# A four-layer kernel: later projections behind the expert blocks, values reordered on the chip, and the third layer's projection ahead of its router

## The chip, the cores and the metric

The kernel runs on 1 core of one Trainium2 chip. The metric is the device time in microseconds of one execution; three executions of the kernel before took 1887.08, 1878.66 and 1885.67 us, median 1885.67. TensorE is called PE, VectorE DVE, ScalarE ACT, GpSimd POOL and SyncE SP in the rows; SP issues most DMAs, and POOL issues the indirect ones, which scatter or gather rows by an index.

## The reference

2048 tokens (2 sequences of 1024) of width 128 pass four layers. Each layer normalises its input x to xn, computes an attention-like branch and an expert branch from xn, and adds both to x. The two layers that the change touches are the first and the third.

First layer. The branch is a mixing across heads, token by token: q = xn Wq + bq; a latent of width 32 (xn Wdown + bdown) is projected up (Wup, bup) to keys k and values v; q and k are rotated (rope); each token has 16 heads of dimension 8, and `att = softmax(q k^T / sqrt(8))` is a 16 x 16 matrix per token, head against head; the output is `att v`, then Wout, bout. The experts: 8 of them, hidden 344, the best 2 per token, `silu(x Wg) * (x Wu)` and then Wd, weighed by a softmax of the two logits.

Third layer. The branch is causal attention with 16 heads of dimension 8 whose softmax runs over the queries (axis 2), so that each key's column is normalised. The experts: 32, hidden 96, the best 4 per token by a sigmoid score plus bias.

The second layer (a selective scan, and experts with a fixed capacity) and the fourth (a dilated attention, and 32 small experts) are the same in both kernels.

## The kernel before, in words

The work is a sequence of blocks of code, one after another: all engines meet at the end of each. Within a block each engine runs its own instructions in the order written, and waits on semaphores. A tile is 128 tokens; there are 16.

Routing (`route_to_slots`, lines 1888 to 2043): PE computes the logits, DVE the best experts and a slot for each (token, choice) in a table of rows sorted by expert, padded to blocks of 128 rows of one expert: 40 blocks in the first layer, 96 in the third. Beside this SP fills the table in DRAM with zeros (line 1943: 5 and 12 DMAs of 512 KB) and prefetches weights. In the third layer POOL clears there the four tiles Q and K of the attention (line 1951).

First layer, `mix_and_experts` (line 2185 on, with `head_mixing` for the mixing). POOL first scatters the 32 (tile, choice) groups of rows into the table (line 2251); SP then loads rows from it, four blocks at a time, four such loads ahead. The mixing runs over the tiles t = 0 to 15 with steps at staggered distances, and the 40 blocks are spread over the tiles t = 4 to 12, four or five to a tile, at five places (`blocks_at(t, place)`). In tiles 4 to 12 POOL does the rotation and the weighing, otherwise DVE.

A block n on PE (`work`): turn the hidden rows a (L2297), up projection of block n+1 (L2289, L2290), down projection (L2307); after the second block of four, turn the next rows (L2279). On ACT: copy the turned hidden rows (L2361), silu of block n+1 (L2352), after the fourth block the output copy (L2368). On DVE: multiply silu and up projection (L2399) for block n+1, after the second of four copy the turned rows (L2405).

The mixing of a tile: `latent` on PE (L314 latent, L315 queries) waits until the bias add of the tile before has read its PSUM banks; `copy_latent` on ACT (L335); `project` on PE (L319, keys and values from the latent); `add_bias` on DVE (L395, L396); rotation (L361 to L365); `scores` (L408), `sum_scores` (L414), `subtract_top` (L419, L423) on DVE; `exp` on ACT (L341, with a load of its function table, as silu needs another); `weigh` (L380), which multiplies the 16 x 16 probabilities with the values by dimension; `sum_weighed` (L428 to L434), `normalise` (L442) on DVE; `turn` and `out` on PE (L326, L330), each copied out by ACT. In the values each head's 8 dimensions lie together, and the weighing reads them with the head as the last index, in steps of 8 elements. In PE's and ACT's order of tile t, `latent(t+2)` stands ahead of the tile's first block and `project(t+2)` behind it.

After the last block POOL gathers the 32 groups of result rows (line 2263); DVE adds them to x (L2450) when all are there.

Third layer (`layer2`, as layers count from 0): the router; then `project_qkv` (V, then Q and K in four chunks, each split into three bf16 parts and stored to DRAM by SP, L501; when all are stored SP loads the first heads, L468), in which POOL scatters the first 44 of 64 groups of rows into the table; then the attention over the first sequence (`column_softmax_attention`, part 0: 32 steps, in each of which POOL divides values, L621, and in the first 20 scatters one more group); then `block_experts`; then the second sequence's attention, in whose steps POOL gathers two groups of results each (L2708).

Of the kernel before, what the change touches and what calls it, by code (L numbers as in the profile page):

```python
# [24 lines left out]
P = 128  # L25
# [221 lines left out]
def head_mixing(nc, g, s, weights, first, late):  # L247
# [8 lines left out]
    lat = s.sb("lat", [32, 2, P])  # L256
    proj = s.sb("proj", [P, 3, 5, P])
# [50 lines left out]


# [81 lines left out]
    def add_bias(dve, t):  # L391
# [4 lines left out]
        nc.vector.tensor_tensor(proj[:, t % 3, 2:5, :], ps[:, KB, 0:384].rearrange("p (a n) -> p a n", a=3), bias[:, 2:5, :],  # L396
# [51 lines left out]
    m.copy_latent, m.exp, m.copy_turned, m.copy_out = copy_latent, exp, copy_turned, copy_out  # L448
    m.rotate, m.weigh, m.weigh_vector = rotate_pool, weigh_pool, weigh_vector
# [22 lines left out]
def project_qkv(nc, g, qk, Vp, Q, K, landed, qscale, send):  # L472
# [5 lines left out]
    with s.ctx:  # L478
# [5 lines left out]
        vproduct = s.sem("v_product")  # L484
        maskd = s.sem("qk_mask_copied")
# [10 lines left out]
        def _(sp):  # L496
# [7 lines left out]
            for e in range(2):  # L504
                stage_heads(sp, nc, qk, Q[e], K[e], e, landed[e])

        @block.gpsimd
        def _(pool):
            send(pool)
# [1378 lines left out]
def route_to_slots(nc, g, layer, r, experts, top, kind, blocks, dispatch, prefetch, clear):  # L1888
# [8 lines left out]
    with s.ctx:  # L1897
        wr, br = g.wr[layer], g.br[layer]
        iota, token, tri, ones, restart = g.iota, g.token, g.tri, g.ones, g.restart[:, 0:E, :]
        zero_rows = s.sb("zero_rows", [P, FILL])  # L1900
# [26 lines left out]
        tiles_cleared = s.sem("rs_tiles_cleared")  # L1927
# [10 lines left out]
        @block.sync  # L1938
        def _(sp):
            sp.wait_ge(zeroed, 1)  # L1940
            table = dispatch[0:blocks * P, :].rearrange("(p i) d -> p (i d)", p=P)
            for a in range(0, blocks * D, FILL):
                sp.dma_start(table[:, a:a + FILL], zero_rows[:]).then_inc(r.cleared, 16)
            prefetch(sp)
            sp.wait_ge(r.cleared, 16 * (blocks * D // FILL))

        @block.gpsimd
        def _(pool):
            nc.gpsimd.memset(zero_rows[:], 0.0).then_inc(zeroed, 1)
            for t in clear:  # L1950
                nc.gpsimd.memset(t[:], 0.0).then_inc(tiles_cleared, 1)
            pool.wait_ge(tiles_cleared, len(clear))
# [232 lines left out]
def mix_and_experts(nc, g, r, mixing, w, wd, wloaded, hidden, experts, blocks, dispatch, results, sent, got, back):  # L2185
# [11 lines left out]
    GROUP = 8  # L2197
    PLACES, FIRST, LAST = 5, 4, 13
    with s.ctx:
# [6 lines left out]
        yo = s.sb("yo", [P, 2, 4, D])  # L2206
        xl = [s.sem(f"me_rows_loaded{e}") for e in range(SLOTS)]
# [18 lines left out]
        def _(sp):  # L2226
# [4 lines left out]
            for q in range(SLOTS):  # L2231
                sp.dma_start(xb[:, q], rows(dispatch, q)).then_inc(xl[q], 16)
            for q in range(QUADS):
# [5 lines left out]
            for e in range(2):  # L2239
                sp.wait_ge(ystored[e], 16 * QUADS // 2)  # L2240

# [25 lines left out]
        def _(pe):  # L2267
# [79 lines left out]
        def _(act):  # L2347
# [25 lines left out]
            for t in range(TILES + 3):  # L2373
                if 3 <= t:
                    mix.copy_turned(act, t - 3)
                if t + 2 < TILES:
                    mix.copy_latent(act, t + 2)
# [4 lines left out]
                for place in range(1, 4):  # L2382
# [8 lines left out]
        def _(dve):  # L2391
# [24 lines left out]

            dve.wait_ge(mix.loaded, mix.all_loaded)
            mix.add_bias(dve, 0)
# [170 lines left out]
def layer0(nc, g, A, scratch):  # L2589
# [6 lines left out]
    with s.ctx:  # L2596
# [19 lines left out]
        def load_weights(sp):  # L2616
# [6 lines left out]
        route_to_slots(nc, g, 0, r, EXPERTS, TOP, "softmax", BLOCKS0, dispatch, load_weights, ())  # L2623
        mix_and_experts(nc, g, r, mixing, w, wd, (wloaded, 2 + len(pieces)), HIDDEN, EXPERTS, BLOCKS0, dispatch, results,
                        g.rows0_sent, g.rows0_back, back)
# [6 lines left out]
def layer2(nc, g, A, scratch):  # L2632
# [5 lines left out]
    with s.ctx:  # L2638
# [7 lines left out]
        EARLY = 44  # L2646
# [10 lines left out]
        def send_early(pool):  # L2657
            send(pool, 0, EARLY)

        def send_late(pool, step):  # L2660
# [3 lines left out]
            elif EARLY + step < MOVES:  # L2664
                send(pool, EARLY + step, EARLY + step + 1)

        ss = open_scope(nc, g)
        with ss.ctx:
# [7 lines left out]
            with sw.ctx:  # L2676
# [4 lines left out]
                def load_weights(sp):  # L2681
# [176 lines left out]
```

## Time and profile before

| | us |
|---|---|
| median of three executions | 1885.67 |
| the profiled execution | 1877.85 |
| its span, first to last instruction | 1876.1 |
| PE busy | 1310.1 (70%) |
| DVE busy | 1209.7 (64%) |
| ACT busy | 773.1 (41%) |
| POOL busy | 520.3 (28%) |
| PE's granted clock, mean | 0.900 of full speed |

Busy shares are means over stages with different limits. The chain that ended last covers only the last few microseconds on the page, so the stages have to be read one by one: the first layer runs from the start to 366.9 us (blocks of experts from 120 to 297), the second to 788, the third from 788 to 1276, the fourth from there. A row of a timeline gives the start, the duration, the engine, the line and operation, output and inputs, and in brackets how long the engine was idle before it and what ended that.

### The profile page before, as it was taken

The numbers are of one execution on the slowest core, as the hardware profiler recorded it, in microseconds if no ns is written. First come the engines' busy times: TensorE is split into PE (matmuls) and PEld (weight loads), VectorE is DVE, ScalarE is ACT, GpSimd is POOL, SyncE is SP. The second block draws the span as 40 slices with busy tenths as digits, with TensorE's granted clock in tenths as the row PEclk, the third lists the DMA queues.
The fourth block names the chain that finished last, engine by engine and source line by source line (L and its number), as shares of the span: only waits on it lengthen the run. The fifth ranks groups of instructions, "written<-read, shape, count | busy, mean of one in ns | idle before, by whom it ended". The sixth has DMA issues, their size and how long they took to land. (4 is left out here: it accounts for less than half of the span.)

```text
span 1876.1 us, 29817 instructions
## 1 busy us (share of the span) xinstructions
PE 1310.1 (70%) x9133; PEld 722.0 (38%) x9162; DVE 1209.7 (64%) x2849; ACT 773.1 (41%) x1812; POOL 520.3 (28%) x432
## 2 busy tenths in 40 slices
PE   2357874158666556532585887766999999998897
PEld 2135552133442222230121772223555555565433
DVE  4676668633359999873675447767666666666523
ACT  0014442011323323202686238853666666666332
POOL 0644437421046766337330004641000000000000
PEclk9998896569889989956898999978999999999998
DMA  5111001120451211075112442211100000000100
GB/s 185 46 45 35 23 17 30 27 73 13 143 171 68 78 68 66 12 238 146 42 35 41 134 125 55 54 27 48 28 19 27 23 15 27 24 18 24 40 1 23
DMA packets 105243, 108.48 MB, mean 58 GB/s; under 512 B 16007, under 2 KB 85159, under 8 KB 104423
## 3 DMA queue, kind: packets, MB, share of 16 engines
q1 hardware_dynamic: 97991, 92.76, 16.5%
q0 software_dynamic: 7168, 14.69, 2.7%
q8 instruction: 41, 0.67, 0.2%
q14 instruction: 43, 0.35, 0.1%
HBM read 67.42 MB, written 31.59 MB: 53 GB/s over the span
## 5 line engine op out<-in xcount | busy, mean ns | idle before, releaser
L725 DVE TENSOR_REDUCE negmax<-ps 128x1 f32<-128x1024 f32 (+7 forms) x256 | 183.8, 749 | 88.2 <-PE ps L648 60.1
L691 ACT ACTIVATE probs<-ps,negmax 128x1024 f32<-128x1024 f32 (+7 forms) x256 | 187.4, 739 | 34.2 <-DVE negmax L725 33.4
L1758 ACT ACTIVATE probs<-masked,negmax 128x256 f32<-128x256 f32 (+1 forms) x256 | 143.9, 562 | 135.3 <-DVE negmax L1824 130.1
L1260 POOL TENSOR_TENSOR drive<-du,b_spread 128x1024 f32<-128x1024 f32 x64 | 150.3, 2353 | 174.3 <-DMA b_spread<-b_rows 107.1
L1210 PE MATMUL ps<-read,ident 128*128 128x512 f32 x256 | 128.2, 625 | 51.1 <-DVE read L1286 51.1
L648 PE MATMUL ps<-Q,K 128*128 128x512 bf16 (+3 forms) x361 | 107.6, 354 | 80.5 <-ACT probs L691 45.4
L1282 DVE TENSOR_TENSOR_SCAN state<-ps,drive 128x1024 f32<-128x1024 f32 x64 | 146.3, 2286 | 5.4 <-POOL drive L1260 5.4
L1686 PE MATMUL ps<-ident,probs 128*128 128x128 f32 x640 | 121.3, 288 | 31.0 <-ACT farT L1766 30.4
L1245 ACT ACTIVATE ps<-delta,A 128x1024 f32<-128x1024 f32 x64 | 71.5, 1118 | 163.8 <-DVE state L1282 163.8
L788 POOL MEMSET combT<- 128x2048 bf16 x1 | 1.8, 1804 | 457.3 <-POOLq L1566 457.3
L1824 DVE CUSTOM_DVE_ANT_0 masked<-ps,mask 128x256 f32<-128x256 f32 (+1 forms) x256 | 122.0, 477 | 1.2 <-PE ps L1673 1.2
L1843 DVE COPY ownT<-ps 128x128 f32<-128x128 f32 x256 | 73.6, 288 | 70.6 <-PE ps L1686 67.9
L1686 PEld LDWEIGHTS ps<-ident,probs 128*128 128x128 f32 x640 | 67.4, 141 | 119.1 <-DVE probs L1838 62.8
L648 PEld LDWEIGHTS ps<-Q,K 128*128 128x128 bf16 x384 | 37.1, 101 | 189.9 <-ACT probs L691 130.9
L1838 DVE TENSOR_SCALAR probs<-probs,inv 128x256 f32<-128x256 f32 (+1 forms) x256 | 98.6, 385 | 4.6
L1210 PEld LDWEIGHTS ps<-read,ident 128*128 128x128 f32 x256 | 47.3, 196 | 115.4 <-DVE read L1286 78.5
L662 PE MATMUL ps<-probs,vdiv 128*32 128x512 f32 (+3 forms) x768 | 85.8, 520 | 4.1 <-POOL vdiv L621 4.0
L1766 ACT COPY farT<-ps 128x128 f32<-128x128 f32 (+1 forms) x256 | 78.5, 306 | 21.2 <-PE ps L1686 19.8
L1831 DVE RECIPROCAL inv<-total 128x1 f32<-128x1 f32 x256 | 41.4, 162 | 68.0 <-PE ps L1673 67.5
L1286 DVE TENSOR_TENSOR read<-state,ps 128x1024 f32<-128x1024 f32 x64 | 78.1, 1221 | 5.0
L380 POOL TENSOR_TENSOR weighed<-prob,proj 128x2048 f32<-128x2048 f32 x9 | 48.7, 5413 | 104.7 <-ACT prob L341 104.7
L1653 PE MATMUL ps<-xnT_by_residue,w 128*128 128x512 f32 x128 | 72.8, 655 | 4.7 <-DVE xnT_by_residue L1866 4.7
(316 smaller groups left out, 2855.8 us busy)
## 6 DMA issues: line engine op xcount, KB each, us to landing
b_spread<-b_rows SPq DMA_DIRECT2D x32, 512.0 KB, 3.6
dispatch<-zero_rows SPq DMA_DIRECT2D x17, 512.0 KB, 4.9
xb<-dispatch SPq DMA_DIRECT2D x34, 256.0 KB, 3.2
results<-yo SPq DMA_DIRECT2D x34, 256.0 KB, 2.4
w<-in_L_w SPq DMA_DIRECT2D x32, 256.0 KB, 3.7
VR<-V SPq DMA_DIRECT2D x256, 32.0 KB, 1.9
qk_parts<-parts SPq DMA_DIRECT2D x8, 384.0 KB, 2.8
Q<-qk_parts SPq DMA_DIRECT2D x48, 64.0 KB
```

Of the source, the lines that this page charges most:

```text
L648: mm = nc.tensor.matmul(ps[:, bank + half, a % CH:CH], K[e][:, h, jt * P:(jt + 1) * P], Q[e][:, h, a:b], start=True, stop=not diag)
L662: mm = nc.tensor.matmul(ps[32 * h:32 * h + 32, AV + half, a % CH:CH], vdiv[:, jt % 2, h, :], probs[:, jt % GROUPS * QUAD + h, a:b], start= ...
L691: nc.scalar.activation(probs[:, u % PR, jt * P:T], src, ACT.Exp, bias=negmax[:, u % PR:u % PR + 1], accum_out=total[:, u % PR:u % PR + 1]) ...
L725: nc.vector.tensor_reduce(negmax[:, u % PR:u % PR + 1], src, AX.X, ALU.max, negate=True).then_inc(mx, 1)
L1210: mm = nc.tensor.matmul(ps[:, Y + 2 * k + half, :], g.ident[:], read[:, e, k, half * CH:(half + 1) * CH], start=False, stop=False, skip_gr ...
L1260: nc.gpsimd.tensor_tensor(drive[:, n % 2, k, :], t.du[:, k, b * T:(b + 1) * T], bsp[:, n % RING, :], ALU.mult).then_inc(drived, 1)
L1282: nc.vector.tensor_tensor_scan(state[:, k, :], wide(DB), drive[:, e, k, :], 0.0, ALU.mult, ALU.add).then_inc(scand, 1)
L1686: mm = nc.tensor.transpose(ps[:, bank, at * P:(at + 1) * P], probs[qt % 2][h][:, k * P:(k + 1) * P], g.ident[:])
L1758: nc.scalar.activation(probs[qt % 2][h][:, 0:m], masked[h][:, 0:m], ACT.Exp, bias=negmax[:, u:u + 1], scale=-1.0, accum_out=total[:, u:u + ...
L1766: nc.scalar.copy(farT[h][:, c0:c1, :, qt, :], src).then_inc(ev_act, 1)
L1824: nc.vector.tensor_tensor_reduce(masked[h][:, 0:m], ps[:, h, 0:m], mask[:, qt, 0:m], 1.0, 3.0e38, ALU.add, ALU.min, accum_out=negmax[:, u: ...
L1838: nc.vector.tensor_scalar(p[:, 0:m], p[:, 0:m], inv[:, u:u + 1], None, ALU.mult).then_inc(divd, 1)
```

## The change

Four edits, in three functions of the first layer's and two of the third layer's path:

- In the first layer's tiles, PE's and ACT's order is now: turn, first block, out, second block, latent, third block, project, fourth and fifth block. It was: turn, latent, first block, project, out, the other blocks.
- The values' columns of Wup and of the bias are copied into an order by dimension on DVE at the start (four copies, `by_dimension`; PE's first up projection waits for them), so that the weighing reads the values with unit step.
- The zero fill of the third layer's table (12 DMAs) moves from its router into the first layer's `mix_and_experts`, behind SP's first row loads; a DVE memset makes the zeros.
- In the third layer the projection runs ahead of the router; SP's first head loads move into the router, the clearing of Q and K from the router into the projection, and all 64 scatters into the first attention half, two a step.

```diff
     def project(pe, t):
         pe.wait_ge(latc, t + 1)
-        nc.tensor.matmul(ps[:, KB, 0:384], lat[:, t % 2, :], wup[:].rearrange("p a n -> p (a n)"),
+        pe.wait_ge(reordered, 4)
+        nc.tensor.matmul(ps[:, KB, 0:384], lat[:, t % 2, :], wkv[:].rearrange("p a n -> p (a n)"),
                          start=True, stop=True).then_inc(projd, 1)
...
+    def by_dimension(dve):
+
+        dve.wait_ge(loaded, ALL)
+        turned_over = lambda a: a.rearrange("p (h d) -> p d h", d=HD)
+        nc.vector.tensor_copy(wkv[:, 0:2, :], wup[:, 0:2, :]).then_inc(reordered, 1)
+        nc.vector.tensor_copy(wkv[:, 2, :].rearrange("p (d h) -> p d h", h=HEADS), turned_over(wup[:, 2, :])).then_inc(reordered, 1)
+        nc.vector.tensor_copy(bkv[:, 0:2, :], bias[:, 2:4, :]).then_inc(reordered, 1)
+        nc.vector.tensor_copy(bkv[:, 2, :].rearrange("p (d h) -> p d h", h=HEADS), turned_over(bias[:, 4, :])).then_inc(reordered, 1)
+        dve.wait_ge(reordered, 4)
...
-        v = proj[:, t % 3, 4, :].rearrange("p (g d) -> p d g", d=HD)[:, None, :, :].to_broadcast([P, HEADS, HD, HEADS])
+        v = proj[:, t % 3, 4, :].rearrange("p (d g) -> p d g", g=HEADS)[:, None, :, :].to_broadcast([P, HEADS, HD, HEADS])
...
             for q in range(SLOTS):
                 sp.dma_start(xb[:, q], rows(dispatch, q)).then_inc(xl[q], 16)
+            sp.wait_ge(zeroed, 1)
+            for a in range(0, clear.shape[1], FILL):
+                sp.dma_start(clear[:, a:a + FILL], zero_rows[:]).then_inc(cleared, 16)
...
                 if 3 <= t:
                     mix.turn(pe, t - 3)
+                for n in blocks_at(t, 0):
+                    work(n)
+                if 3 <= t:
+                    mix.out(pe, t - 3)
+                for n in blocks_at(t, 1):
+                    work(n)
                 if t + 2 < TILES:
                     mix.latent(pe, t + 2)
-                for n in blocks_at(t, 0):
+                for n in blocks_at(t, 2):
                     work(n)
                 if t + 2 < TILES:
                     mix.project(pe, t + 2)
-                if 3 <= t:
-                    mix.out(pe, t - 3)
-                for place in range(1, PLACES):
+                for place in range(3, PLACES):
                     for n in blocks_at(t, place):
                         work(n)
...
-            elif EARLY + step < MOVES:
-                send(pool, EARLY + step, EARLY + step + 1)
+            else:
+                send(pool, 2 * step, 2 * step + 2)
...
-                route_to_slots(nc, g, 2, r, EXPERTS, TOP, "sigmoid", BLOCKS2, dispatch, load_weights, (*Q, *K))
-                project_qkv(nc, g, scratch["qk"], Vp, Q, K, landed, float(HD) ** -0.5, send_early)
-                column_softmax_attention(nc, g, scratch["qk"], Vp, Q, K, landed, outT, 0, send_late, weights_loaded)
+                project_qkv(nc, g, scratch["qk"], Vp, Q, K, float(HD) ** -0.5)
+                route_to_slots(nc, g, 2, r, EXPERTS, TOP, "sigmoid", BLOCKS2, None, load_heads_and_weights)
+                column_softmax_attention(nc, g, scratch["qk"], Vp, Q, K, landed, outT, 0, send_at, weights_loaded)
```

## Rows read from the trace of the kernel before

**Rows 1.** Busy time by stretch: window, its length, each engine, clock, DMA share, GB/s

```profile
57.50:120.10 62.60, 21.72 (x40) 7.95 (x40) 55.70 (x66) 4.49 (x13) 47.56 (x33) 1.00 0.14 45
120.10:296.70 176.60, 137.77 (x641) 98.06 (x641) 107.21 (x141) 76.77 (x143) 70.16 (x54) 0.91 0.09 25
...
802.40:839.60 37.20, 8.23 (x35) 7.12 (x36) 28.88 (x81) 2.17 (x3) 14.79 (x5) 0.50 0.90 296
839.60:901.40 61.80, 18.39 (x48) 8.81 (x48) 19.51 (x29) 9.77 (x16) 44.08 (x44) 0.58 0.43 123
901.40:1029.60 128.20, 93.45 (x693) 29.75 (x704) 92.66 (x160) 103.16 (x261) 29.51 (x57) 0.91 0.16 36
1127.60:1258.10 130.50, 95.66 (x692) 30.08 (x704) 92.89 (x160) 103.42 (x261) 71.30 (x101) 0.89 0.19 47
```

**Rows 2.** Groups by line on DVE, first layer: count, busy us, mean ns, idle before

```profile
L408 DVE TENSOR_TENSOR prod<-qk 128x2048 f32<-128x2048 f32 x16 | 37.1, 2317 | 0.0
...
L380 DVE TENSOR_TENSOR weighed<-prob,proj 128x2048 f32<-128x2048 f32 x7 | 26.8, 3831 | 0.5 <-ACT prob L341 0.5
L2399 DVE TENSOR_TENSOR a<-act_g,ps 128x344 f32<-128x344 f32 x40 | 20.4, 509 | 55.9 <-PE ps L2290 53.4 <-issue 2.5
```

**Rows 3.** Timeline of all engines over one tile boundary in the first layer

```profile
164.38 0.51 DVE L2399 TENSOR_TENSOR a<-act_g,ps 128x344 f32<-128x344 f32 x1 [1.01 <-PE ps L2290]
...
166.95 0.42 ACT L341 ACTIVATE prob<-less 128x256 f32<-128x256 f32 x1
...
167.90 0.55 DVE L396 TENSOR_TENSOR proj<-ps,bias 128x384 f32<-128x384 f32 x1
...
168.50 0.64 PE L314 MATMUL ps<-xnT,wdown 128*32 128x128 f32 x2 [3.38 <-DVE proj L396]
...
170.08 0.85 PE L2297 MATMUL ps<-ident,a 128*128 128x128 f32 x3
...
170.97 0.48 ACT L2361 COPY aT<-ps 128x384 f32<-128x384 f32 x1 [1.43 <-PE ps L2297]
...
171.46 1.28 ACT L2352 ACT_TABLE_LOAD   x1
...
172.76 0.46 ACT L2352 ACTIVATE act_g<-ps 128x344 f32<-128x344 f32 x1
...
173.05 0.91 PE L319 MATMUL ps<-wup,lat 32*128 32x384 f32 x2
...
173.30 0.51 DVE L2399 TENSOR_TENSOR a<-act_g,ps 128x344 f32<-128x344 f32 x1 [4.86 <-PE ps L2290]
```

**Rows 4.** Timeline of SP's issues and of POOL at the third layer's projection

```profile
874.45 2.04 SPq L468 DMA_DIRECT2D Q<-qk_parts  x6
...
896.51 0.97 POOL L2654 DMA_INDIRECT dispatch<-xn,slot  x1 [0.30 <-issue]
```

**Rows 5.** Timeline of ACT at the end of the two attention halves

```profile
1021.05 1.01 ACT L701 COPY outT<-ps 128x1024 f32<-128x1024 f32 x1 [1.08 <-PE ps L662]
1029.63 1.28 ACT L2158 ACT_TABLE_LOAD   x1 [7.57 <-PEq L570]
...
1251.30 1.01 ACT L701 COPY outT<-ps 128x1024 f32<-128x1024 f32 x1 [2.83 <-PE ps L662]
```

**Rows 6.** Timeline of POOL and DVE after the last expert block

```profile
309.10 0.94 POOL L2263 DMA_INDIRECT back<-results,slot  x1 [0.30 <-issue]
310.14 3.83 DVE L380 TENSOR_TENSOR weighed<-prob,proj 128x2048 f32<-128x2048 f32 x1
310.35 4.45 POOL L2263 DMA_INDIRECT back<-results,slot  x1 [0.30 <-issue]
```

**Rows 7.** Timeline of DVE: waits in the first, second and last tile with blocks

```profile
124.15 0.69 DVE L2405 COPY xT<-ps 128x512 f32<-128x512 f32 x1 [3.14 <-PE ps L2279]
...
152.94 0.51 DVE L2399 TENSOR_TENSOR a<-act_g,ps 128x344 f32<-128x344 f32 x1 [4.85 <-PE ps L2290]
...
285.71 0.51 DVE L2399 TENSOR_TENSOR a<-act_g,ps 128x344 f32<-128x344 f32 x1 [4.86 <-PE ps L2290]
```

More of the change, by code:

```diff
@@ L256, in head_mixing @@
     lat = s.sb("lat", [32, 2, P])
+    wkv = s.sb("wkv", [32, 3, P])
+    bkv = s.sb("bkv", [P, 3, P])
+    reordered = s.sem("hm_values_reordered")
     proj = s.sb("proj", [P, 3, 5, P])
@@ L395, in add_bias @@
         nc.vector.tensor_tensor(proj[:, t % 3, 0:2, :], ps[:, QB, 0:256].rearrange("p (a n) -> p a n", a=2), bias[:, 0:2, :], ALU.add)
-        nc.vector.tensor_tensor(proj[:, t % 3, 2:5, :], ps[:, KB, 0:384].rearrange("p (a n) -> p a n", a=3), bias[:, 2:5, :],
+        nc.vector.tensor_tensor(proj[:, t % 3, 2:5, :], ps[:, KB, 0:384].rearrange("p (a n) -> p a n", a=3), bkv[:],
                                 ALU.add).then_inc(biased, 1)
@@ L503, in _ @@
                 sp.wait_ge(stored[j], 16 * NCH)
-            for e in range(2):
-                stage_heads(sp, nc, qk, Q[e], K[e], e, landed[e])
         @block.gpsimd
         def _(pool):
-            send(pool)
+            for t in (*Q, *K):
+                nc.gpsimd.memset(t[:], 0.0).then_inc(tiles_cleared, 1)
+            pool.wait_ge(tiles_cleared, 4)
         @block.tensor
@@ L1885, in _, with route_to_slots @@
             copy_turned(end, 1, KT - 1, 1)
-def route_to_slots(nc, g, layer, r, experts, top, kind, blocks, dispatch, prefetch, clear):
+def route_to_slots(nc, g, layer, r, experts, top, kind, blocks, dispatch, prefetch):
     s = open_scope(nc, g)
@@ L1899, in route_to_slots @@
         iota, token, tri, ones, restart = g.iota, g.token, g.tri, g.ones, g.restart[:, 0:E, :]
-        zero_rows = s.sb("zero_rows", [P, FILL])
+        zero_rows = s.sb("zero_rows", [P, FILL]) if dispatch is not None else None
         logit = s.sb("logit", [P, TILES, E])
@@ L1939, in _ @@
         def _(sp):
[L1940 to L1943, printed above, removed]
+            if dispatch is not None:
+                sp.wait_ge(zeroed, 1)
+                table = dispatch[0:blocks * P, :].rearrange("(p i) d -> p (i d)", p=P)
+                for a in range(0, blocks * D, FILL):
+                    sp.dma_start(table[:, a:a + FILL], zero_rows[:]).then_inc(r.cleared, 16)
             prefetch(sp)
-            sp.wait_ge(r.cleared, 16 * (blocks * D // FILL))
+            if dispatch is not None:
+                sp.wait_ge(r.cleared, 16 * (blocks * D // FILL))
         @block.gpsimd
         def _(pool):
[L1949 to L1952, printed above, removed]
+            if dispatch is not None:
+                nc.gpsimd.memset(zero_rows[:], 0.0).then_inc(zeroed, 1)
         @block.tensor
@@ L2182, in _, with mix_and_experts @@
                 nc.vector.tensor_copy(aT[:], ps[0:hidden, AT, :]).then_inc(acopied, 1)
-def mix_and_experts(nc, g, r, mixing, w, wd, wloaded, hidden, experts, blocks, dispatch, results, sent, got, back):
+def mix_and_experts(nc, g, r, mixing, w, wd, wloaded, hidden, experts, blocks, dispatch, results, sent, got, back, clear):
     s = open_scope(nc, g)
@@ L2197, in mix_and_experts @@
     GROUP = 8
+    FILL = 1024
     PLACES, FIRST, LAST = 5, 4, 13
@@ L2381, in _ @@
                     mix.copy_out(act, t - 3)
-                for place in range(1, 4):
+                for n in blocks_at(t, 1):
+                    work(n)
+                if t + 2 < TILES:
+                    mix.copy_latent(act, t + 2)
+                for place in range(2, 4):
                     for n in blocks_at(t, place):
@@ L2415, in work @@
                     copy_rows(q + 1)
+            nc.vector.memset(zero_rows[:], 0.0).then_inc(zeroed, 1)
             dve.wait_ge(mix.loaded, mix.all_loaded)
+            mix.by_dimension(dve)
             mix.add_bias(dve, 0)
@@ L2621, in load_weights @@
                 sp.dma_start(wd[at:at + m, j, e, :], W["wd"][row % P:row % P + m, row // P, :]).then_inc(wloaded, 16)
-        route_to_slots(nc, g, 0, r, EXPERTS, TOP, "softmax", BLOCKS0, dispatch, load_weights, ())
+        route_to_slots(nc, g, 0, r, EXPERTS, TOP, "softmax", BLOCKS0, dispatch, load_weights)
         mix_and_experts(nc, g, r, mixing, w, wd, (wloaded, 2 + len(pieces)), HIDDEN, EXPERTS, BLOCKS0, dispatch, results,
-                        g.rows0_sent, g.rows0_back, back)
+                        g.rows0_sent, g.rows0_back, back,
+                        scratch["dispatch2"].rearrange("(p i) d -> p (i d)", p=P))
 def layer1(nc, g, A, scratch):
@@ L2645, in layer2 @@
         MOVES = TOP * TILES
-        EARLY = 44
         def send(pool, a, b):
@@ L2655, in send, with send_at @@
                                              g.xn[:, i, :], None).then_inc(sent[half], 16)
-        def send_early(pool):
-            send(pool, 0, EARLY)
-        def send_late(pool, step):
+        def send_at(pool, step):
             if step is None:
@@ L2679, in layer2, with load_heads_and_weights @@
                 wloaded = sw.sem("w_loaded")
-                def load_weights(sp):
+                def load_heads_and_weights(sp):
+                    for e in range(2):
+                        stage_heads(sp, nc, scratch["qk"], Q[e], K[e], e, landed[e])
                     sp.dma_start(w[:, 0], W["wg"].rearrange("p f n -> p (f n)")).then_inc(wloaded, 16)
```

11 lines of the change are left out of this document (7 added, 4 removed).

## The prediction

> **What bounds the kernel now.** I read the stretches first. [rows 1] gives the busy time of each engine in the stages that the change touches: 62.6 and 176.6 us of the first layer's mixing and experts (before the first expert block, and with blocks), then the third layer's router (37.2 us), its projection (61.8), its first attention half (128.2) and its second (130.5). The reader is to see two things there. In the 176.6 us no engine is full: PE is busy 137.8, DVE 107.2, ACT 76.8; so they wait for one another in turn. In the 61.8 us of the projection PE is busy 18.4, DVE 19.5, ACT 9.8, but POOL 44.1: only POOL has work to the end.
>
> The groups by line [rows 2] then show what DVE waits for among the blocks: 55.9 us ahead of 40 multiplications a<-act_g (L2399), nearly all for PE's up projection. They show too that the weighing (L380) takes 3.83 us on DVE for 2048 elements where the score product (L408), of the same size and also of two operands in SBUF, takes 2.32.
>
> The timeline of one tile boundary [rows 3] shows the wait itself. DVE ends its multiplication at 164.89, sums, and adds the next bias until 168.45. PE has stopped meanwhile: it holds the next tile's latent projection (L314) at the head of its order, which may not overwrite the bank before that bias add has read it (3.38 us idle). Only then come the block's transposes (170.08), the copy, the silu (172.76) and, at 173.30, the multiplication, 4.86 us after DVE was free.
>
> **Projection ahead of the router, rows moved in the attention.** Before, the projection starts at 839.6 and its own work is over when SP, which waits for the stored parts, issues the first head load at 874.45 [rows 4]: 874.45 - 839.6 = 34.9 us. The stage still lasts 61.8, for POOL's 44 row moves, the last of which starts at 896.51. After, the moves are gone from here, the head loads go into the router, and the memsets of Q and K come in on POOL (they are in POOL's 14.8 us of the router's stretch) and fit beside 34.9 us of other work. The router keeps its 37.2 us: its DVE is busy 28.9 and the rest is waiting in its own chain. SP loses 12 fills there and gains 24 head loads (6 of them take 2.04 us to issue [rows 4], so 8.2 us in all); these and the weights, which SP issued in the same stretch before behind the fills, stay under 37. So 37.2 + 61.8 = 99.0 becomes 34.9 + 37.2 = 72.1: 26.9 us less. What the memsets could cost DVE or spare the router lies between -2 and 2 by the length of one DVE operation of this size [rows 2]; I take 0.
>
> The first attention half now has 64 row moves, two a step, instead of 20. The second half has had 64 of its own, gathers instead of scatters, with POOL busy 71.3 us against 29.5 [rows 1], so (71.3 - 29.5) / 44 = 0.95 us for each more. It lasts 130.5 against 128.2. Its last output copy starts at 1251.30 - 1127.6 = 123.7 against 1021.05 - 901.4 = 119.7 [rows 5], 4 us later, for in the short steps two moves take longer than the step. In the first half 7.57 us of ACT's waiting follow that copy [rows 5], while the last head loads land, and cover part of it. The cost lies between 0 and 4; I take 2, near the difference of the stretches. If the cover were gone it would be the 4. The third layer gives 26.9 - 2 = 24.9, say 25.
>
> **Values by dimension.** The reordered values give the weighing's second operand unit stride in its last dimension, as in L408. Seven weighings run on DVE; each goes from 3.83 towards 2.32, 1.51 less (0 if the broadcast were the cause). Four stand in the first stretch, where DVE is busy 55.7 of 62.6: 6.0 less. Against it come a memset and four copies on DVE ahead of PE's first up projection. The longest row of that size class, the bias add of 384 columns, is 0.55 [rows 3], so between 0 (DVE waits for PE there anyway) and 2.75; I take 0.5. Start: 5.5. The first blocks' rows must be there as early: POOL's scattering, which releases them, is stretched by the same weighings, so it shortens with them.
>
> The other three weighings stand in the last stretch, whose end POOL sets: it gathers 32 rows' tiles, and DVE waits for them at the end. [rows 6] shows a gather of 0.94 us and one that begins 0.21 after a weighing and lasts 4.45, until 0.83 after its end; three of the gathers are so long. So a weighing that is 1.51 shorter gives back 1.51 on POOL, three times: 4.5. Nine weighings run on POOL, whose 70.2 us of 176.6 are no bound; nothing is counted for them.
>
> The rule that speaks against the last step: the Trainium skill (SBUF — State Buffer, Who interferes with whom) infers that tensor_tensor takes only the shared read interface, so that it should not hold up descriptor generation on GpSimd. By that rule the tail's 4.5 would be 0. The gather of 4.45 beside a tensor_tensor says the opposite here, and I go by it.
>
> **The order among the blocks.** With the block's steps first, PE can turn the block's hidden rows as soon as a is written (164.89), and its up projection is done long before 168.45. What is late next is ACT: its exp ends at 167.37 [rows 3], then come two copies (0.48 the longer, 0.7 for both), the table load (1.28) and the silu (0.46, to 169.8). DVE then multiplies at 169.9 instead of 173.30: 3.4 less. Eight tiles (the second to the ninth) have such a wait, 2.61 to 4.86, the first and the last of them in [rows 7], 33.5 us together. Where the tile before had five blocks the silu table is loaded already and the wait is about 2.6, of which 1.6 to all may go; where ACT had no output to copy ahead of its exp, all 4.8 may go. I take 3.2 a tile, 26 us.
>
> What comes back: the latent projection (1.58 on PE, from 168.50 to 170.08) now stands between the second block and the third, while DVE has the norm and the 2.3 us product, and is covered. The up projection for the next tile (0.91 in [rows 3], twice that, 1.8, at the lower of the clock's two levels) now stands between the third block and the fourth, where DVE has only the top and the subtraction, 0.85 together: the fourth multiplication is later by between 0 and 1.8. I take 0.8, eight times: 6.4. Net 26 - 6.4 = 20. In the first tile with blocks the latent projection stood ahead of the transposes of the first rows, and DVE waited 3.14 for these [rows 7]; I count 3. Together 23; the bounds are 0 (everything that leaves comes back between the blocks) and the whole 55.9 of [rows 2].
>
> The 12 fills of the third layer's table now follow the first row loads on SP. In the router's stretch they and the weights ran at 296 GB/s; 6.3 MB at that rate are 21 us, in a stretch where the DMA engines are 0.09 busy. The next rows to be loaded are needed 16 blocks later, some 70 us at 176.6 / 40 a block. Cost 0; without that room one row load late by up to 21.
>
> **Sum.** 25 + 5.5 + 4.5 + 23 = 58. The profiled execution took 1877.85 (span 1876.1 and 1.75 around it): 1877.85 - 58 = 1819.9. The median of the three runs, 1885.67, lies 7.8 above that execution, so I add 3: 1823. Inside 0.5%, 9.4 us, a change of this kernel could not be told from none.
>
> **Rivals.** (a) The new order only moves the wait: what DVE no longer waits for ahead of the first block it waits for ahead of the fourth. For it: the 0.85 us of cover there. Against: a whole up projection behind it takes 1.8 at most. The 23 goes to 0: 1846. (b) The alternation loosens altogether, PE stops less at the tile boundaries and stays at its upper level (the granted clock of the stretch is 0.91 now), and most of the 55.9 goes: 30 more, 1793. Against: ACT's two table loads a tile stay. (c) The weighing does not get faster, since the broadcast and not the stride is slow. Against: L408 has two broadcast operands. 10 less gain: 1833. (d) The gathers of the last stretch are not shortened by the weighings: 4.5 less gain, 1827. The rule of the Trainium skill named above (SBUF — State Buffer, Who interferes with whom) would have it so. (e) Slower than before: POOL becomes the bound of the first attention half because each scatter beside DVE's work stretches to the 4.45 of [rows 6]: 64 x (4.45 + 0.30) = 304 us against 128.2, 176 more, 1823 + 176 = 1999. It outweighs the gain from (128.2 + 58) / 32 = 5.8 us a step, a move of 2.9, on. Against: 44 moves cost 0.95 each in the second half.
>
> **Chances.** Forecast 0.60 (its own range 1807 to 1838), (a) 0.15, (b) 0.10, (c) 0.06, (d) 0.05, (e) 0.04. The range 1796 to 1849 takes in all but (e), (b)'s outer part and the edges. Faster by over 0.5%: all but (e) and a remainder, 0.94; within it 0.02; slower 0.04.
>
> **What would show it.** A first head load some 35 us after the third layer's projection begins, and the attention some 27 us earlier; the weighing on DVE near 2.3 us and the longest gathers near 2.9; the first multiplication of a tile within 2 us of the bias add; a new wait ahead of the fourth. I am wrong if the idle time ahead of L2399 stays near 56, if POOL's moves hold the attention's last steps up by more than 4 us, or if the third layer's projection lasts much longer beside the memsets.

## The result, and the profile after

The changed kernel takes 1824.03 us (median of four executions, 1822.42 to 1828.45) beside 1886.38 for the kernel before on the same chip: a ratio of 0.9682, 95% interval 0.9661 to 0.9703. The prediction was 1823 with a range of 1796 to 1849. The profiled execution took 1823.6 us, its span is 1821.8: 54.3 less than the span before, where the sum of the prediction had 58.

Stage by stage of the two profiled executions, a plus being time saved:

| stage | before, us | after, us | saved | predicted |
|---|---|---|---|---|
| first layer to the last bias add ahead of the blocks | 120.12 | 114.66 | 5.5 | 5.5 |
| nine tiles with expert blocks | 176.6 | 153.0 | 23.6 | 23 |
| from there to the end of the layer | 70.2 | 64.7 | 5.5 | 4.5 |
| third layer, projection and router | 99.0 | 69.2 | 29.8 | 26.9 |
| first attention half | 128.2 | 136.0 | -7.8 | -2 |
| second attention half | 130.8 | 133.7 | -2.9 | 0 |
| all other stages | | | 0.6 | 0 |

The same stretches as in [rows 1], with the order of projection and router exchanged: window, its length, busy time of PE, PEld, DVE, ACT and POOL, granted clock, DMA share and rate.

```profile
57.99:114.66 56.67, 21.79 (x40) 7.95 (x40) 51.12 (x71) 5.77 (x14) 44.44 (x33) 1.00 0.11 38
114.66:267.68 153.02, 125.65 (x641) 89.71 (x641) 112.58 (x141) 74.50 (x142) 73.81 (x54) 0.98 0.22 75
767.44:800.17 32.73, 16.33 (x48) 6.77 (x48) 20.68 (x29) 9.73 (x16) 13.95 (x4) 0.69 0.28 96
800.17:836.65 36.48, 8.66 (x37) 7.18 (x38) 27.16 (x81) 2.17 (x3) 0.00 (x0) 0.50 0.74 173
836.65:972.60 135.95, 99.96 (x704) 30.44 (x704) 92.67 (x160) 103.45 (x262) 72.76 (x101) 0.86 0.22 55
1070.84:1204.58 133.74, 103.05 (x705) 30.89 (x705) 93.15 (x160) 103.59 (x261) 71.33 (x101) 0.84 0.21 46
```

The reader is to see that the projection (third row) is now over before POOL would have moved a single row, and that POOL's work has turned up in the attention half (fifth row), where POOL is busy 72.76 us instead of 29.51. ACT is busy 103.45 us there as before, but the half lasts 135.95 us instead of 128.20.

The groups by line that answer to [rows 2], with the norm, which had not stood there:

```profile
L422 DVE TENSOR_TENSOR prod<-qk 128x2048 f32<-128x2048 f32 x16 | 38.1, 2379 | 0.0
...
L2427 DVE TENSOR_TENSOR a<-act_g,ps 128x344 f32<-128x344 f32 x40 | 20.2, 506 | 28.5 <-PE ps L2312 23.2 <-issue 5.1
...
L394 DVE TENSOR_TENSOR weighed<-prob,proj 128x2048 f32<-128x2048 f32 x7 | 16.0, 2280 | 0.5 <-ACT prob L355 0.5
...
L456 DVE TENSOR_TENSOR norm<-mixed,inv 128x128 f32<-128x128 f32 x16 | 10.2, 639 | 0.0
```

The weighing is at 2.28 us, the idle time ahead of the multiplication at 28.5 instead of 55.9. The norm took 0.33 a time in the kernel before (5.2 us in 16) and takes 0.64 now, and the product 2.38 instead of 2.32: some 6 us on DVE that no step of the prediction counted.

One tile boundary on DVE, to be read against [rows 3]:

```profile
173.87 0.51 DVE L2427 TENSOR_TENSOR a<-act_g,ps 128x344 f32<-128x344 f32 x1 [1.93 <-issue]
174.30 0.42 DVE L409 TENSOR_TENSOR proj<-ps,bias 128x256 f32<-128x256 f32 x1
174.64 0.55 DVE L410 TENSOR_TENSOR proj<-ps,bkv 128x384 f32<-128x384 f32 x1
176.19 0.51 DVE L2427 TENSOR_TENSOR a<-act_g,ps 128x344 f32<-128x344 f32 x1 [1.00 <-PE ps L2312]
...
186.74 0.51 DVE L2427 TENSOR_TENSOR a<-act_g,ps 128x344 f32<-128x344 f32 x1 [1.54 <-PE ps L2312]
```

The first multiplication behind the bias add waits 1.00 us (4.81 in the same tile before, 4.86 in that of [rows 3]); the fourth one of the tile waits 1.54 instead of 1.01. Over the second to the ninth tile the first waits are 1.31, 1.31, 1.00, 0, 0, 0, 1.00 and 0: 4.6 us where they were 33.5. The waits ahead of the fourth block, first tile included, are 13.3 instead of 8.1.

A gather beside a weighing in the last stretch, as in [rows 6], on POOL and DVE:

```profile
280.19 2.28 DVE L394 TENSOR_TENSOR weighed<-prob,proj 128x2048 f32<-128x2048 f32 x1
...
280.40 2.88 POOL L2285 DMA_INDIRECT back<-results,slot  x1 [0.30 <-issue]
```

2.88 us instead of 4.45, again until 0.8 us after the weighing's end.

### The profile page after: what moved, and what is told of

It is laid out like the page before. It is cut to its first block and busy times, and to the rows that moved or that the text cites. A ratio compares the mean times of both kernels' runs of the same rounds, so it can differ in the third digit from the quotient of the medians.

```text
span 1821.8 us, 29866 instructions
## 1 busy us (share of the span) xinstructions
PE 1309.9 (72%) x9162; PEld 711.4 (39%) x9162; DVE 1204.6 (66%) x2854; ACT 772.7 (42%) x1812; POOL 513.1 (28%) x431
## 5 line engine op out<-in xcount | busy, mean ns | idle before, releaser
L707 ACT ACTIVATE probs<-ps,negmax 128x1024 f32<-128x1024 f32 (+7 forms) x256 | 187.7, 739 | 40.9 <-DVE negmax L741 40.4
L664 PE MATMUL ps<-Q,K 128*128 128x512 bf16 (+3 forms) x384 | 121.1, 373 | 53.2 <-ACT probs L707 40.2
L1689 PE MATMUL ps<-K,Q 64*32 64x256 f32 (+1 forms) x2048 | 71.1, 335 | 0.0
```

The lines of the kernel that those rows point to most:

```text
L664: mm = nc.tensor.matmul(ps[:, bank + half, a % CH:CH], K[e][:, h, jt * P:(jt + 1) * P], Q[e][:, h, a:b], start=True, stop=not diag)
L707: nc.scalar.activation(probs[:, u % PR, jt * P:T], src, ACT.Exp, bias=negmax[:, u % PR:u % PR + 1], accum_out=total[:, u % PR:u % PR + 1]) ...
```

## The experiments

Each is the kernel before or the changed kernel with one edit. Times are medians; the time beside one, and the ratio, are those to the kernel before in the same series.

**The parts alone.** values_only:

```diff
 kernel before
+            mix.by_dimension(dve)
-        v = proj[:, t % 3, 4, :].rearrange("p (g d) -> p d g", d=HD)...
+        v = proj[:, t % 3, 4, :].rearrange("p (d g) -> p d g", g=HEADS)...
```

> The kernel before with the reordered values alone (wkv, bkv and the weighing that reads them; without the memset of zero rows); the order of the tiles and the third layer stay. My theory: the start gives 5.5 to 6 us (four weighings on DVE 1.5 shorter, the four copies 0.5 to 1 against it) and the last stretch 4.5 to 5.5 (three gathers that stand beside a weighing shorten with it, POOL's own weighings are 0.9 shorter): 9 to 12 us faster than before. Rival: the gathers do not depend on the weighing beside them, then only the start stays, 5 to 6 us, and the longest gather stays at 4.45. A second rival: what the start gains is lost again in the wait for the first rows, 4 to 5 us.

1870.99 beside 1884.78, ratio 0.9933 (0.991 to 0.9956), 13.8 us: more than the 9 to 12 expected, but the interval reaches from 8 to 17. In the trace the first layer ends at 354.5 instead of 366.9: 5.9 at the start, 0.9 among the blocks, 5.6 in the last stretch. A weighing and the gather beside it:

```profile
302.35 2.27 DVE L394 TENSOR_TENSOR weighed<-prob,proj 128x2048 f32<-128x2048 f32 x1
...
302.57 2.87 POOL L2278 DMA_INDIRECT back<-results,slot  x1 [0.30 <-issue]
```

The gather beside the weighing is 2.87, so its length depends on the weighing, and the rival that left the tail out falls. The 5.6 us of the last stretch are three such gathers, each 1.55 shorter, and POOL's own last weighing, 0.9 shorter (5.42 to 4.49).

order_only:

```diff
 kernel before, PE (ACT alike)
-                if t + 2 < TILES:
-                    mix.latent(pe, t + 2)
                 for n in blocks_at(t, 0):
                     work(n)
+                if 3 <= t:
+                    mix.out(pe, t - 3)
+                for n in blocks_at(t, 1):
+                    work(n)
+                if t + 2 < TILES:
+                    mix.latent(pe, t + 2)
...
```

> The kernel before with the new order of PE and ACT among the expert blocks alone; values and third layer stay. My theory: idle time ahead of the multiplication falls from 55.9 to about 29 us and the time by 20 to 24 us. Rival: the gain needs the shorter weighings on POOL and DVE as well (the weighing on POOL takes 5.4 us here, and the norm beside POOL's work is stretched), then 10 to 16 us.

1864.13, ratio 0.9888 (0.9862 to 0.9914), 20.7 us; the nine tiles take 154.9 instead of 176.6, and the rest of the first layer is the same within 0.5. The time is within the 20 to 24 expected, so the gain does not need the shorter weighings. The idle time is that of the changed kernel, but the norm is longer still:

```profile
L2405 DVE TENSOR_TENSOR a<-act_g,ps 128x344 f32<-128x344 f32 x40 | 20.3, 507 | 28.5 <-PE ps L2290 23.3 <-issue 5.1
...
L442 DVE TENSOR_TENSOR norm<-mixed,inv 128x128 f32<-128x128 f32 x16 | 14.6, 915 | 0.0
```

So the new order brings the norm's stretching with it (values_only has the norm at 0.32), and the shorter weighing on POOL, which comes with the reordered values, takes 4.4 us of it back (14.6 to 10.2).

third_only:

```diff
 kernel before
-                route_to_slots(..., load_weights, (*Q, *K))
-                project_qkv(..., landed, ..., send_early)
+                project_qkv(...)
+                route_to_slots(..., None, load_heads_and_weights)
-                column_softmax_attention(..., send_late, weights_loaded)
+                column_softmax_attention(..., send_at, weights_loaded)
 and the fills of the third layer's table in the first layer
```

> The kernel before with the third layer's part alone (projection ahead of the router, all 64 row moves in the first attention half two a step, table cleared in the first layer by DVE's memset and SP's 12 fills); values and order of the first layer stay. My theory: projection and router 29.8 us shorter, the first attention half 7.8 longer, the start 0.9 later at most: 21 to 23 us faster. Rival: the higher granted clock of the projection came from the earlier parts of the change, then 2 us less, 19 to 20.

1862.26, ratio 0.9887 (0.9862 to 0.9913), 22.5 us. Projection and router take 69.2, as in the changed kernel, with the first head load 32.7 after the start; the first attention half takes 138.1. The first layer is 0.5 shorter, so the fills and DVE's memset cost nothing there. The projection has its higher clock (0.69) here without the other parts, so the rival falls.

**The first attention half.** spread:

```diff
 changed kernel
+        MOVED = [3, 2, 2, 2, 2, 1, 3, 2] + 2 * [4, 2, 2, 2, 1, 1, 3, 2] + [4, 2, 2, 2, 1, 1, 1, 0]
-                send(pool, 2 * step, 2 * step + 2)
+                send(pool, sum(MOVED[:step]), sum(MOVED[:step + 1]))
```

> The changed kernel with the 64 row moves of the first attention half dealt out by the length of the steps (3 or 4 in the long ones, 1 in the shortest, none in the last) instead of two in every step. My theory: the short steps are held up by POOL's two moves (2.96 us with the division against 2.2 and 2.7 us) and the last moves land after the attention's end; without both the half takes 128 to 132 us instead of 136, the whole 4 to 8 us less than the changed kernel, so 54 + 4 to 8 = 66 to 70 us faster than before. Rival: 64 moves cost the half what they cost wherever they stand (contention, the clock of 0.86), then the time is that of the changed kernel within 2 us, 60 to 63 us faster than before.

1815.54, ratio 0.9638 (0.9607 to 0.9668): 8.5 us less than the changed kernel. The half, and ACT's end of it in this kernel and in the changed one:

```profile
834.98:962.56 127.58, 94.31 (x693) 29.82 (x704) 92.78 (x160) 103.41 (x261) 72.54 (x101) 0.90 0.23 61
```

```profile
954.76 1.01 ACT L717 COPY outT<-ps 128x1024 f32<-128x1024 f32 x1 [1.08 <-PE ps L678]
962.56 1.28 ACT L2173 ACT_TABLE_LOAD   x1 [6.79 <-PEq L586]
```

```profile
962.10 1.01 ACT L717 COPY outT<-ps 128x1024 f32<-128x1024 f32 x1 [2.96 <-PE ps L678]
972.60 1.28 ACT L2173 ACT_TABLE_LOAD   x1 [9.48 <-PEq L586]
```

With the same 64 moves and the same busy POOL the half takes 127.6, and the last copy starts 119.8 us after its beginning, as before the change (119.7); in the changed kernel it starts at 125.5, and 9.5 us follow it instead of 6.8. So 64 moves do not by themselves make the half longer. The edit is worth 8.5 us of the kernel's time; how much of that is the place of the moves and how much the clock, which is 0.90 here and 0.86 in the changed kernel, is taken up below.

wait_later:

```diff
 changed kernel
-            if step is None:
-                for half in range(2):
-                    pool.wait_ge(sent[half], 16 * MOVES // 2)
+        (the same wait on SP, ahead of the first row load of the expert blocks)
```

> The changed kernel without POOL's wait for the last row moves at the end of the first attention half; SP waits for them ahead of the first row load of the expert blocks. My theory: of the 8.5 us from POOL's last move to the next block about 3 are the landing of the last moves, and the rest the end of the block, whose last work is the landing of the head loads: 0 to 3 us faster than the changed kernel, since the rows must have landed before the first load anyway. Rival: POOL's end of the block waits for its queue whether it is told to or not, then no change at all in the stretch (136 us) and the gap of 8.5 stays.

1823.43, ratio 0.9687 (0.9662 to 0.9712): no change that the times can tell. In the trace the half is 134.4 (136.0), the gap behind the last move 7.1 instead of 8.8, and the expert blocks keep their 98.1 us. The 1.5 us are less than the 3.7 by which the half differs between the two traces of the changed kernel, so no gain is shown.

changed_again:

```diff
 changed kernel, nothing edited
```

> The changed kernel once more, as the measure for the two others on the same chip: 1820 to 1828 us, 57 to 66 faster than before. My theory has its first attention half at 134 to 138 us again; a theory by which the 8 us of that half were one execution's clock would have it at 128 to 131.

1824.02 beside 1882.03, ratio 0.9693 (0.9668 to 0.9718). The half took 139.7 us, so the loss is no accident of one execution; the clock was low again, 0.85.

**The order among the blocks.** project_later:

```diff
 changed kernel, PE
-                for n in blocks_at(t, 2):
-                    work(n)
+                for place in (2, 3):
+                    for n in blocks_at(t, place):
+                        work(n)
                 if t + 2 < TILES:
                     mix.project(pe, t + 2)
-                for place in range(3, PLACES):
+                (the fifth block behind it)
```

> The changed kernel with the up projection of the tile after next one block later on PE, behind the tile's fourth block instead of between the third and the fourth. My theory: the wait of 1.0 to 1.8 us ahead of the fourth multiplication, about 1.5 in each tile, is that projection; it goes, and behind the fourth block DVE has the sums and the weighed sum (2.9 us) as cover: idle time ahead of the multiplication falls from 28.5 to 16 to 20 us and the time by 6 to 12 us against the changed kernel, 60 to 72 faster than before. Rival: that wait is the chain transposes, copy, up projection of the block itself and has nothing to do with the projection, then within 2 us of the changed kernel.

1821.04, ratio 0.9678 (0.9648 to 0.9707): 3 us less, which the times alone can't tell from none. In the traces the nine tiles take 147.6 us, and 146.8 to 147.6 in the three later kernels with this edit, against 151.1 to 155.2 in the five with the projection ahead of the fourth block (the changed kernel, changed_again, wait_later, spread and spread_both): about 5. I had expected 6 to 12, and missed. The fourth multiplication still waits:

```profile
198.83 0.51 DVE L2427 TENSOR_TENSOR a<-act_g,ps 128x344 f32<-128x344 f32 x1 [1.01 <-PE ps L2312]
```

1.01 us is what the block's own chain of transposes, copy and up projection leaves over there, as it did before the change; only the 0.5 above it was the other tile's projection.

norm_early:

```diff
 changed kernel, DVE
-                if 2 <= t:
-                    mix.normalise(dve, t - 2)
...
                     mix.sum_weighed(dve, t - 1)
+                    mix.normalise(dve, t - 1)
```

> The changed kernel with DVE's normalisation directly behind the weighed sum that it divides, in the tile before, instead of behind the first block. My theory: an operation of DVE that reads two operands from SBUF does not run beside POOL's weighing, it waits for the end of it (norm 0.88 at 192.19 while POOL's weighing ends at 192.92); directly behind the weighed sum the norm would wait for it much longer, 2 to 3 us in eight or nine tiles: the norm's mean rises from 0.64 to 1.5 to 2 us and the time by 10 to 20 us against the changed kernel. Rival: POOL's rotation, which follows the bias add, stretches the norm; ahead of the bias add it is then at 0.28 to 0.33 again and the time falls by 3 to 5 us.

1841.24, ratio 0.978 (0.9754 to 0.9806): 17 us slower than the changed kernel; the norm's mean is 1.77 us. One of them, with POOL's weighing:

```profile
176.60 4.48 POOL L394 TENSOR_TENSOR weighed<-prob,proj 128x2048 f32<-128x2048 f32 x1 [9.87 <-ACT prob L355]
176.85 4.38 DVE L456 TENSOR_TENSOR norm<-mixed,inv 128x128 f32<-128x128 f32 x1
```

An operation of 0.28 us takes 4.38 and ends 0.15 us behind POOL's. All nine stretched norms of this run, 0.68 to 4.38 us long, lie beside a weighing, end just behind it, and touch no rotation, so the rival falls.

**Putting the gains together.** spread_both:

```diff
 spread, fetch of the second half
-                for n in range(2 * step, 2 * step + 2) if step is not None else []:
+                for n in range(sum(MOVED[:step]), sum(MOVED[:step + 1])) if step is not None else []:
```

> The changed kernel with the row moves of both attention halves dealt out by the length of the steps, 64 scatters in the first half as in the run before this and the 64 gathers of the second half by the same list. My theory: the second half loses the 3.8 us by which its last steps were late and 1 to 3 at its end, 4 to 7 us beyond the first half's 8.4: 12 to 16 us less than the changed kernel, 66 to 78 faster than before. Rival: gathers land later than scatters and the projection behind the half waits for them anyway, then only the first half's 8.

1813.51, ratio 0.963 (0.9593 to 0.9668). The second half takes 126.7 us instead of 131.7 in the run of spread, so the stage gains 5; the time, 2 us less, can't tell. The rival that the projection waits for the gathers anyway is wrong by the trace: the half ends 5 us earlier, and the projection with it. The row to hold against the second half in [rows 1], 130.50 us at the same clock:

```profile
1062.94:1189.68 126.74, 96.82 (x693) 30.41 (x705) 92.97 (x160) 103.37 (x261) 71.21 (x101) 0.89 0.21 49
```

both_edits:

```diff
 spread_both, PE
-                for n in blocks_at(t, 2):
+                for place in (2, 3):
                 (the rest as in project_later)
```

> The changed kernel with the row moves of both attention halves dealt out by step length and the up projection behind the fourth block. My theory: the three gains stand in stages that follow one another and add: 8.4 in the first half, 4 to 5 in the second, 3 to 5 among the expert blocks: 13 to 18 us less than the changed kernel. Rival: what two of them gain is given back in the stages behind them, as the second half's 5 us in the trace of one execution came out as 2 in the times: 8 to 12.

1806.15, ratio 0.9609 (0.9579 to 0.9639): 17.9 us less than changed_again in the same series, 75.9 less than the kernel before. That is inside the 13 to 18 of the theory and beyond the 8 to 12 of the rival. Its nine tiles and its two halves:

```profile
114.37:261.16 146.79, 121.88 (x639) 86.75 (x640) 112.06 (x141) 75.00 (x141) 73.90 (x54) 1.00 0.23 78
830.92:961.86 130.94, 96.50 (x704) 29.87 (x704) 92.75 (x160) 103.40 (x262) 72.60 (x101) 0.89 0.23 59
1060.03:1184.72 124.69, 95.36 (x704) 29.75 (x705) 92.67 (x160) 103.24 (x261) 71.25 (x101) 0.92 0.19 49
```

no_landing_wait:

```diff
 both_edits, SP in the attention
-            for e in range(2):
-                sp.wait_ge(landed[e], 192 * min((FIRST + PART) // 2 + 1, STEPS // 2))
```

> The kernel of the run before this one without SP's wait for the landing of the head loads at the end of each attention half (the next half's PE waits for them itself). My theory: with the moves dealt out, the 6.8 to 7.7 us behind ACT's last copy of the first half are these loads and the end of the block; POOL's end needs 4 to 5 us from its last move, so 2 to 4 us go, 2 to 4 less than both_edits. Rival: POOL's end of the block decides alone, then within 1 us of both_edits.

1806.64, ratio 0.9599 (0.9573 to 0.9625): no gain, as the rival had it. In the trace the half is 127.6 us instead of 130.9, but the times do not show it. The gap from POOL's last move to the next block is 8.9 us (12.0 in both_edits) with no wait for the head loads at all.

no_waits_at_end:

```diff
 no_landing_wait, POOL's end of the first half
-                for half in range(2):
-                    pool.wait_ge(sent[half], 16 * MOVES // 2)
         (the same wait on SP, as in wait_later)
```

> The kernel of no_landing_wait with POOL's wait for its last row moves gone from the end of the first attention half too (SP waits for them ahead of the first row load, as in wait_later), so that nothing in the half waits for a transfer at its end. My theory: the 8.9 us from POOL's last move to the next block were this wait, since the moves land behind the head loads that are still on the way; without both waits the gap falls to the 4 to 6 us that other blocks show, 3 to 4 us of the half, and part of it comes back in SP's wait ahead of the first rows: 1 to 4 us faster than no_landing_wait. Rival: the end of a block waits for POOL's descriptors by itself, then the gap stays near 9 and the time is that of no_landing_wait within 1.5 us.

1808.10, ratio 0.9604 (0.9585 to 0.9623). The gap falls to 6.0 and the half to 125.1 us, the shortest of all, but the times show nothing of it. Between my theory and the rival the gap speaks for the theory; the 1 to 4 us of time that it promised are not there.

## Why the prediction was right, and where it was not

**Projection ahead of the router.** Predicted 26.9, measured 29.8. The forecast kept both stages at their lengths. The projection came out at 32.7 instead of 34.9; over these microseconds its granted clock is 0.69 instead of 0.65, and PE is busy 16.3 instead of 18.4. The new order alone does not secure that: both_edits and no_waits_at_end have it too, and there the projection takes 34.5 and 34.7 us at 0.65, against 32.7 in the nine other traces. What raises the clock in those is not shown. The router is 0.7 shorter.

**The first attention half: the step that missed.** The term "between 0 and 4; I take 2" measured 7.8 us in the two profiled executions, outside its bounds. Over all traces, the half with 20 moves took 128.2, 130.2 and 134.4 us, the half with two moves a step and POOL's wait at its end 135.8 to 139.7 (five traces, mean 137.2): 6.3 between the means. The 7.8 us of the two traces have three parts.

The first is the mechanism of the prediction, short steps in which two moves take longer than the step. A step is the time from one of POOL's divisions to the next. Four steps of 2.19 us now last 2.69, and the last one, of 1.58, lasts 2.73; the steps behind them give back 0.3, and 2.9 us remain. Two of these steps in the changed kernel:

```profile
955.66 0.23 POOL L637 TENSOR_TENSOR vdiv<-V,inv 128x32 f32<-128x32 f32 x1
956.06 1.01 POOL L2684 DMA_INDIRECT dispatch<-xn,slot  x1 [0.16 <-issue]
957.37 0.97 POOL L2684 DMA_INDIRECT dispatch<-xn,slot  x1 [0.30 <-issue]
958.35 0.26 POOL L637 TENSOR_TENSOR vdiv<-V,inv 128x32 f32<-128x32 f32 x1
...
961.09 0.25 POOL L637 TENSOR_TENSOR vdiv<-V,inv 128x32 f32<-128x32 f32 x1
```

No idle time stands ahead of the two later divisions: POOL sets these steps, 2.69 and 2.74 us long. In the kernel before the same two took 2.19 and 1.58.

The second part is about 3 us in longer steps, in which POOL is idle for part of the time; with the first it makes the last copy 5.8 us late. The third is the time behind that copy. The prediction called its 7.57 us a cover, but none of it went: ACT's wait there became 9.48. These two parts are not shown to be the price of the moves, because order_only, with the 20 moves of the kernel before, has them too. Its half begins at 882.15, and ends with

```profile
1005.93 1.01 ACT L701 COPY outT<-ps 128x1024 f32<-128x1024 f32 x1 [1.07 <-PE ps L662]
1016.57 1.28 ACT L2158 ACT_TABLE_LOAD   x1 [9.63 <-PEq L570]
```

The last copy starts 123.8 us after the beginning, 4.1 later than in the kernel before, and 9.63 us of waiting follow; its short steps last 2.19 and 1.58 as before, and its clock is 0.84. In values_only, also with 20 moves but at 0.91, the copy is not late and 9.49 us follow it. So the price of the short steps, for which the prediction allowed up to 4 us, measured 2.9. What failed is the cover, which was none, and the bound of 4, which left no room for a half that is longer at a lower clock. The sign "by more than 4 us" is met by the last copy, 5.8 us late, but not by the steps that POOL holds up. Rival (e) falls: the scatters of this half take 0.95 to 1.06 us each.

What stays open is the clock. The halves with two moves a step all had 0.84 to 0.86 (six traces), those with the moves dealt out 0.89 to 0.91 (five), and those with 20 moves 0.91, 0.91 and 0.84. Whether the waiting lowers the clock or the two only went together, no run here separates in the first half. In the second half they can be compared at one clock: at 0.89 it took 130.8, 132.2 and 132.2 us with two moves a step (before, values_only, wait_later) and 126.7, 126.9 and 126.9 with the moves dealt out (spread_both, no_landing_wait, no_waits_at_end). There the place of the moves is worth about 5 us with no help from the clock.

**Values by dimension.** Start 5.5 as predicted. The tail's 4.5 came out at 5.5, the rest being POOL's own last weighing, which delays the first gather and which the prediction counted at nothing. Rivals (c) and (d) are excluded by values_only. The rule of the Trainium skill that stood against the tail (SBUF — State Buffer, Who interferes with whom) is contradicted a second time: the gather's length followed the weighing's.

**The order among the blocks.** 23 predicted, 23.6 measured, by errors that cancel. The first waits lost 28.9 and not 26; the later fourth blocks cost 5.2 and not 6.4; the first tile, for which 3 was counted, became 1.5 shorter (27.1 to 25.6 us). Against that stand some 6 us of DVE, norm and product stretched beside POOL, which the prediction left out. Over the nine tiles together DVE's idle time fell by 29.0 us (69.4 to 40.4) and its busy time rose by 5.4. Rival (a) is wrong: what moved to the fourth block is 5 us of 29.

The first tile shows a step that went wrong: that the rows of the first blocks would be there as much earlier as the start is shorter. In order_only DVE does not wait for these rows at all, and the tile takes 21.8 us. In the changed kernel DVE comes to this tile 6.0 us earlier than there, but POOL's last scatter ends only 3.1 us earlier, and DVE waits 2.36 us for the rows. So some 2.4 of the 5.5 us that the start gives come back here.

The granted clock rose from 0.91 to 0.98, a part of what rival (b) described, but the gain does not hang on it: in changed_again the nine tiles took 155.2 us at 0.91, and in third_only, in the old order, 176.1 at 0.88.

**The sum.** 58 predicted for the profiled execution, 54.3 measured. The attention's 5.8 too much and the second half's 2.9, which is the same program at a lower clock (0.84 against 0.89), stand against 2.9 more from the projection and 2 from the rest. That the median came within about 1 us is luck: in part this, and in part the 3 us that were added towards the median.

## What to carry to other kernels

Work that one engine does between the steps of a pipeline has to be dealt out by the length of the steps: equal shares fit the mean step and hold up the short ones, here by 2.9 us in one half, and dealing them out gave the kernel 8.5 us, whatever the clock had of that. Before the whole of a stage's loss is put down to an edit, look how long the stage can be without it: here it took 134.4 us in one trace with the old moves and 135.9 in one with the new. Before time behind the last result is counted as cover, see whether any of it goes when that result is late; here none did. When waiting goes, operations of two engines come to stand beside each other that did not before; look what each of them takes when they meet.

## What had not been expected of the hardware

A 0.28 us operation of DVE with two operands in SBUF took up to 4.38 us beside POOL's weighing and ended with it. The Trainium skill (SBUF — State Buffer, Who interferes with whom) states that a VectorE instruction with two SBUF inputs contends with a GpSimd instruction that reads SBUF; the two rows of norm_early, 4.48 us on POOL and 4.38 on DVE, agree with it, and the prediction, which quoted the same section for the gathers, did not apply it to the norm.

The same attention half with the same 20 moves took 128.2 to 134.4 us in three profiled executions, with granted clocks of 0.91, 0.91 and 0.84, and the third layer's projection, in one and the same order, 32.7 us at 0.68 to 0.69 or 34.5 and 34.7 at 0.65. A gain of a few microseconds in one stage of one trace, as with no_waits_at_end, is no gain of the kernel until the times show it.
